# Adjacency loads of 2 MB in 16384-byte runs, three buffers, against 1 MB in 8192-byte runs, six buffers

### Which function is being tuned?

```python
h = jnp.maximum(_layernorm(x, axis=-1), 0.0)
support = (h @ weight).reshape(-1, 4, 64).transpose(1, 0, 2)
f1 = jnp.einsum('hnd,hd->hn', support, weight_u[..., 0])[:, None, :]
f2 = jnp.einsum('hnd,hd->hn', support, weight_v[..., 0])[:, :, None]
masked = jax.nn.leaky_relu(f1 + f2, 0.2) * adj
mask = masked != 0
m = max over the row of masked where mask (0 if there is none)
e = jnp.where(mask, jnp.exp(masked - m), 0)
attn = e / e.sum(axis=2)            # 0 where the row has no neighbour
out = jnp.einsum('hnm,hmd->hnd', attn, support).transpose(1, 0, 2).reshape(-1, 256)
x = x + out + bias + h @ proj_w.T + proj_b
```

### Which lines change?

A tile's 4 MB come in two units of 2 MB, 4096 columns of each row (16384 bytes), where there were four of 1 MB and 2048 columns (8192 bytes); three are held instead of six. A unit takes TensorE 8 matmuls instead of 4. In the first stage a unit is packed at every second step instead of at each. The constants also go through `UT = BITS // UNITS`, the shape of `adj_raw`, and the halves `UNITS // 2` in the output groups, which stay halves of a tile (one unit instead of two).

```diff
@@ -18,8 +18,8 @@
 LOAD = 4
-UNITS = 4
-HELD = 6
+UNITS = 2
+HELD = 3
 GS = 2
@@ -395,8 +395,8 @@
                         project(LOAD * g + q - 1)
                     if q == 1:
                         pack_places(g + 1)
-                    if q > 0:
-                        pack_unit(g + 1, q - 1)
+                    if q > 0 and q % UNITS == 0:
+                        pack_unit(g + 1, q // UNITS - 1)
```

### What does the profiler show before the change?

How to read it: one execution, slowest core, us unless ns; L and a number is a source line. 1 busy time by engine, 2 the same in 40 slices (tenths; PEclk the granted TensorE clock), 3 DMA queues, 4 the chain that set the end, 5 groups by cost and what they waited for, 6 DMA issues and landing times.

```text
span 907.8 us, 11337 instructions
## 1 busy us (share of the span) xinstructions
PE 722.4 (80%) x3015; PEld 442.2 (49%) x3015; DVE 650.2 (72%) x2781; ACT 128.2 (14%) x478; POOL 530.2 (58%) x598
## 2 busy tenths in 40 slices
PE   3989999999466877887878788887777888778855
PEld 0656666666223444454544445454444554445543
DVE  4566666665156877967879697787978778796864
ACT  0223333323110001000001000001100000100010
POOL 4444445554275667666666676666766666666350
PEclk9999999999666988888899788889987888987966
DMA  8999999999798999999999999999999999999220
GB/s 314 415 396 407 412 412 410 419 411 417 307 373 301 370 404 406 400 394 370 398 383 390 408 370 406 382 375 382 402 408 360 398 392 377 388 399 398 97 62 20
DMA packets 82624, 329.83 MB, mean 363 GB/s; under 512 B 13472, under 2 KB 40274, under 8 KB 49792
## 3 DMA queue, kind: packets, MB, share of 16 engines
q1 hardware_dynamic: 46464, 277.89, 76.4%
q0 software_dynamic: 18432, 34.30, 10.8%
q10 hardware_dynamic: 17664, 16.91, 5.4%
HBM read 328.99 MB, written 16.91 MB: 381 GB/s over the span
## 4 chain that ended last, share of the span: by engine, by line
DVE 43%; PE 30%; issue 15%; DMA 4%; another core or an unknown queue 3%; ACT 2%; POOL 1%; ACTq 0%; POOLq 0%; SPq 0%
DVE att L865 8%; PE ps_words L377 8%; PE ps_agg L358 6%; PE ps_two L358 6%; DVE cand L721 6%; DVE out_tile L877 5%; PE ps_agg L438 4%; PE ps_two L377 3%; DVE codes_rest L746 2%; DMA support_table<-att 2%; DVE onehotT L809 1%; DMA adj_raw<-in_adj 1%; DVE record L745 1%; DMA att<-in_x 1%
## 5 line engine op out<-in xcount | busy, mean ns | idle before, releaser
L657 POOL DMA_INDIRECT att<-support_table,idx x384 | 417.1, 1086 | 237.0 <-issue 107.4
L438 PE MATMUL ps_agg<-att,ident 128*128 128x260 f32 x640 | 190.1, 454 | 22.6 <-DVE att L865 19.5
L377 PE MATMUL ps_words<-adj_raw,pack_w 128*128 128x512 fp8e4 x640 | 183.5, 424 | 22.1 <-DMA adj_raw<-in_adj 19.2
L438 PEld LDWEIGHTS ps_agg<-att,ident 128*128 128x128 f32 x640 | 145.3, 233 | 59.5 <-issue 33.1
L377 PE MATMUL ps_two<-adj_raw,pack_w 128*128 128x512 fp8e4 x384 | 116.9, 453 | 22.1 <-DMA adj_raw<-in_adj 22.0
L377 PEld LDWEIGHTS ps_words<-adj_raw,pack_w 128*128 128x128 bf16 x640 | 61.7, 105 | 119.8 <-issue 41.8
L865 DVE TENSOR_TENSOR att<-att 128x1536 f32<-128x1536 f32 x64 | 109.5, 1749 | 0.6 <-ACT att L572 0.6
L721 DVE MAX8 cand<-ps_words 128x8 f32<-128x128 f32 x320 | 67.0, 280 | 37.1 <-PE ps_words L377 35.9
L648 POOL COPY record<-att 128x8 f32<-128x8 f32 x64 | 13.4, 210 | 116.3 <-ACT att L514 116.3
L377 PEld LDWEIGHTS ps_two<-adj_raw,pack_w 128*128 128x128 bf16 x384 | 38.2, 110 | 86.8 <-DMA adj_raw<-in_adj 30.2
L358 PE MATMUL ps_agg<-w_all,hT 128*128 128x260 f32 x256 | 63.0, 389 | 4.1 <-ACT hT L510 4.1
(11 more groups left out here) (118 smaller groups left out, 804.7 us busy)
## 6 DMA issues: line engine op xcount, KB each, us to landing
adj_raw<-in_adj SPq DMA_DIRECT2D x256, 1024.0 KB
support_table<-att ACTq DMA_DIRECT2D x16, 520.0 KB, 15.4
att<-in_x SPq DMA_DIRECT2D x16, 512.0 KB, 7.7
out<-out_tile ACTq DMA_DIRECT2D x64, 128.0 KB
att<-support_table,idx POOLq DMA_INDIRECT x384
w_all<-in_proj_wT SPq DMA_DIRECT2D x2, 128.0 KB, 5.7
w_all<-in_weight SPq DMA_DIRECT2D x2, 128.0 KB, 6.1
uv_row<-in_weight_u SPq DMA_DIRECT2D x1, 128.0 KB, 3.7
```

What stands on the lines that cost most here:

```text
L377: mm = nc.tensor.matmul(ps_words[buffer_of(t)][:, k * 512:(k + 1) * 512], pack_w[:, u * UT + s, :], adj_low[:, n % HELD, s, k * 512:(k + 1 ...
L438: mm = nc.tensor.matmul(ps_agg[:, b, 0:ROW], ident[:] if k < OWN else onehotT[:, g % RING, b], gathered[:, g % RING, b, k], start=(k == 0) ...
L657: pool.indirect_dma_start(gathered[:, g % RING, b, k, :], None, table, bass.IndirectOffsetOnAxis(idx[:, g % RING, b, k:k + 1], 0), bounds_ ...
```

### How long did it take before?

| | before |
|---|---|
| median of 3 runs | 906.32 us |
| the profiled execution, and its span | 909.56 us, 907.8 us |
| TensorE matmul busy | 722.4 us (80%) |
| VectorE busy | 650.2 us (72%) |
| GpSimd busy | 530.2 us (58%) |
| moved by DMA | 329.83 MB, mean 363 GB/s |
| DMA busy share, 40 slices in tenths | 8999999999798999999999999999999999999220 |
| DMA packets | 82624 |

### What happened to the run time?

Slower: a run takes 5.3% more time than it did.

The changed kernel takes 957.03 us (median of 10 runs, 949.65 to 966.36), the kernel before 907.81 us (median of 10 runs beside them). The ratio is 1.0533, with a 95% interval of 1.0497 to 1.0569; it leaves out the slow run of 966.36 us. The prediction was 914 us, at most 938.

The account below looks back on a forecast made before the run. The prediction took the DMA engines to bound the kernel while the adjacency matrix streams. It summed 906 + 12 (less cushion, coarser hand-over, later gathers) - 4 (longer runs) = 914 us, with a range of 896 to 938 us.

Parts of the forecast that it names:

- The bound: Whole adjacency stream: DMA engines bound the kernel, at 411 GB/s in the first stage, 388 to 393 in the output groups.
- The gathers, the step that failed: Output groups: gathers share engines with packets twice as long, so each lands later on a group's path; within the 12 us.
- 12 us for everything that slows the groups: Output groups: about 24 us already lost between 320 and 820 us grows by about half, 12 us, gathers included.
- The cushion: Output groups: 4 MB on their way instead of 5, 2.7 us less cushion, half tiles packed 1.7 us later; within 12 us.
- What follows the last load: After the last adjacency load: about 68 us, hardly changes.
- The gain of longer runs: Whole adjacency stream: doubled contiguous runs help the rate a little, 3 to 5 us.
- the rival that ended at 890 us: TensorE slack hides coarser hand-over, rate rises about 2%, 840 us of stream shrink by 16; faster by over 0.5%: 0.24.

### Why was the prediction wrong: the direction held, the size and the main cause did not?

**The main cause.** Runs of 16384 bytes in the adjacency stream make the gathers of support rows land late. With the runs put back to 8192 bytes, and the 2 MB units, the three buffers and the 2 MB transfers left as changed, the kernel took 916.8 us; with two transfers of 1 MB per unit it took 910.4 us; the changed kernel took 957.0 us, the kernel before 907.8 us. So the run length carries about 40 of the 49 us, and the ring and the large transfers together at most about the other 9.

**How it costs time.** An adjacency packet occupied an engine for 0.327 us before and 0.648 us after, and a gather needs 3 packets on each engine. With one packet of the stream ahead of each, a gather takes 1.24 us by the sum before and 2.2 us after, while GpSimd issues one each 1.30 us. The traces have the gathers landing 1.40 us apart before, as fast as they were issued, with the last of a group in after 6.0 us. After, in the groups that met the full stream, they landed 2.04 us apart against 1.45 us between issues, and the last was in after 11.9 to 14.6 us. With short runs put back, at either size of transfer, it was 4.5 to 7.0 us again. So the long run tips the gathers from keeping up to falling 0.6 us further behind with each. The alternation packet by packet is inferred from such sums, which come out somewhat high (2.2 us against 2.04; with packets of 1.19 us, 4.0 us against 3.2); no trace shows an engine's order of packets. The lag then goes around a loop: scores, packing of the second half of the next tile, words, indices, gathers. Between 320 and 820 us the share of the DMA engines fell from 1.00 to 0.92, and their rate from 391 to 362 GB/s.

**The bound.** The prediction took the kernel as bound by the DMA engines during the stream. That held before. After, between 320 and 820 us, TensorE waited 0.4 us in all for adjacency units, where it had waited 41 us; the groups were held up by the gathers, whose landing takes 12% of the span in the chain of work that ended last, where before it is not among the chain's largest parts.

**The gathers, the step that failed.** The prediction added 12 us for everything that slows the groups. It said that packets twice as long would make each gather land later, on the path of a group, but gave that no price of its own and left it in the same 12 us. It was about 40 us. The trace before had what was needed: 18432 packets for 384 gathers over 16 engines, the engine time of both queues, and the 1.30 us between gathers. By the sum the gathers kept up by 0.06 us each; a queue that close to its limit does not lose in proportion when its service slows, it tips over.

**The cushion, put too high.** The 12 us were argued from 4 MB instead of 5 MB on their way and a hand-over of 2 MB at once. With that ring kept and each unit loaded in two transfers of 8192-byte runs the kernel took 910.4 us, against 908.4 us for the kernel before beside it, a ratio of 1.0015 (0.9986 to 1.0043): nothing that can be measured. With one transfer of short runs per unit, as large as in the changed kernel, it took 916.8 us, 8.8 us above the kernel before; why is open. A fourth buffer with long runs took 960.3 us and won nothing back. What the ring did cost is in the first stage, 395 GB/s with three buffers against 411 before and 413 with four, and with short runs the first gather came 2.5 us later. In the changed kernel it came 6.9 us later, and the rest of that is open too.

**What follows the last load.** The prediction had it at about 68 us and hardly changing. In the trace before it was 71.2 us, and it grew to 82.1 us; 10.8 us of the growth are on the way from the last load to the last gather: the gathers were that much further behind when the stream ended.

**The gain of longer runs.** The 3 to 5 us forecast over the whole stream did not show. With long runs in the first stage alone the kernel took 910.0 us, with none 910.4 us. A quarter of the forecast, which is that stage's part, would be lost in the noise of some 3 us; 2% there, as in the rival that ended at 890 us, would have been 4 to 5 us and did not show either. By the queue's share an engine spent 0.648 us on 16384 bytes where it had spent 2 x 0.327 us, 1% less, so a gain of the forecast's size can't be excluded where no gathers run. Where they run it is covered by the loss.

### What carries over to other kernels?

Where a stream of large loads shares the DMA engines with small, latency-bound transfers, the length of the stream's contiguous run is a term of its own: work out the small transfer's packets per engine times the stream's packet time and compare it with the rate at which they are issued. If the stream is already at its full rate, as here at 8192 bytes, a longer run brings nothing that could be measured, and may tip the small queue over. Such a sum shows where the limit lies; the lag itself is to be read from a trace. When a change alters run length, transfer size and buffer count at once, put back one of them at a time; here the two that looked dangerous, fewer buffers and larger transfers, cost at most 9 of the 49 us.

### What was not expected of the hardware?

- Loading a 2 MB unit as two transfers of 64 rows each, with the same runs and bytes, took the kernel to 1597.7 us: 206 GB/s, though the DMA engines were busy for 95% of the time or more up to 820 us, and 1.19 us per packet of 16384 bytes against 0.648 us when all 128 rows were in one transfer. A busy DMA share near 1 did not mean a full rate.
- The lag of the gathers grew more than in proportion to the other queue's packet time. The last gather of a group landed about 6 us after its issue at 0.327 us per packet, 11.9 to 14.6 us at 0.648 us and 31.4 to 39.1 us at 1.19 us (in the groups that met the full stream), while the gathers' own engine time was 0.26 us per engine and gather in both main kernels and 0.43 us in the last.
